# Attention scores in tiles of 64 keys x 2 heads, with the causal mask in spare operand rows

## The edit

A score tile now has 64 keys of two heads on its 128 partitions. `kb` holds the keys block-diagonally (48 rows: 3 terms x 2 heads x 8), `qm` the queries of both heads above each other, two rows the maxima, and the last 64 rows, otherwise zero, hold a pattern that adds -BIG to later keys when the diagonal block is multiplied with all 128 rows; the blocks behind it use 65 rows. The matmuls and vector instructions of the mask are gone. V has 64 keys of two heads on the partitions, with the heads in different columns. Exponentials cover 1024, 512 and 1024 columns for eight heads. `qm` and `kb` are buffered by sequence, not by pair. The order of heads in the weights, the layout of `qk_parts` and the V projection (64 tokens a tile) follow from this.

```diff
-        qk_dram = nc.dram_tensor("qk_parts", (PAIRS, 4, P, PT), F16, kind="Internal").ap()
+        qk_dram = nc.dram_tensor("qk_parts", (PAIRS, 2, 4, P, T), F16, kind="Internal").ap()
...
-        kp = [[sb(f"kp{i}{hh}", [P, G, PT], F16) for hh in range(HG)] for i in range(2)]
-        vp = [sb(f"vp{i}", [P, 2, H, CH]) for i in range(2)]
+        qm = [sb(f"qm{i}", [P, HP, T], F16) for i in range(2)]
+        kb = [sb(f"kb{i}", [P, HP, NKQ, 2, KQ], F16) for i in range(2)]
+        vp = [sb(f"vp{i}", [P, NKQ, HP, CH]) for i in range(2)]
...
+                sp.dma_start(qm[i][P - KQ:P].rearrange("p h t -> p (h t)"), a["qlate"]).then_inc(s_init, 16)
+                sp.dma_start(kb[i][P - KQ:P].rearrange("p h c s k -> p (h c s k)"), a["kpick"]).then_inc(s_init, 16)
+                sp.dma_start(kb[i][PR_ROWS:PR_ROWS + 2].rearrange("p h c s k -> p (h c s k)"), a["kown"]).then_inc(s_init, 16)
...
-            def load_main_operands(n, v):
+            def load_main_operands(n, b_):
                 for term, part in enumerate((Q_HI, Q_HI, Q_LO)):
-                    sp.dma_start(qm[v][32 * term:32 * term + 32], part_rows(n, part)).then_inc(qm_loaded[v], 16)
+                    r0 = 2 * DH * term
+                    dst = qm[b_][r0:r0 + 2 * DH].rearrange("r h t -> r (h t)")
+                    sp.dma_start(dst, pair_rows(n, b_, part)).then_inc(qm_loaded[b_], 16)
                 for term, part in enumerate((K_HI, K_LO, K_HI)):
-                    for hh in range(HG):
-                        r0 = 32 * term + DH * hh
-                        src = part_rows(n, part)[DH * hh:DH * hh + DH]
-                        sp.dma_start(kp[v][hh][r0:r0 + DH], src).then_inc(kp_loaded[v], 16)
+                    for s in range(2):
+                        r0 = 2 * DH * term + DH * s
+                        dst = kb[b_][r0:r0 + DH, :, :, s, :].rearrange("r h c k -> r (h c) k")
+                        src = pair_rows(n, b_, part)[DH * s:DH * s + DH].rearrange("r (e k) -> r e k", k=KQ)
+                        sp.dma_start(dst, src).then_inc(kb_loaded[b_], 16)
...
-                if within(n, 0, PAIRS - 1):
-                    need(sp, s1_ps, 8 * n)
-                    load_main_operands(n + 1, w)
-                if within(n, -1, PAIRS - 1):
-                    for b_ in range(2):
+                for b_ in range(2):
+                    if within(n, 0, PAIRS - 1):
+                        need(sp, s_ps, 3 * (STEPS * n + 2 * b_ + 2))
+                        load_main_operands(n + 1, b_)
+                    if within(n, -1, PAIRS - 1):
                         sp.wait_ge(mt_done, 2 * (n + 1) + b_ + 1)
...
+            def scores(b_, s, j):
+
+                pr = HP // 2 * s + j
+                for c, dst in ((0, bank(j % 3)[:, 0:T]), (1, bank(j % 3)[:, T:T + 192]), (3, bank(j % 3)[:, 448:512])):
+                    q0 = KQ * c
+                    ins = nc.tensor.matmul(dst[:, 0:KQ], kb[b_][:, pr, c].rearrange("p s k -> p (s k)"),
+                                           qm[b_][:, pr, q0:q0 + KQ], start=True, stop=True)
+                    if c < NKQ - 1:
+                        ins = nc.tensor.matmul(dst[:, KQ:T - KQ * c], kb[b_][0:OPEN_ROWS, pr, c].rearrange("p s k -> p (s k)"),
+                                               qm[b_][0:OPEN_ROWS, pr, q0 + KQ:T], start=True, stop=True)
+                return ins
...
+            def weighted_sum(q, b_, s):
+
+                for c in range(NKQ):
+                    for j in range(HP // 2):
+                        dst = bank(6)[CH * j:CH * j + CH, s * T + KQ * c:(s + 1) * T]
+                        off = {0: UNIT * j, 1: UNIT * j + T, 2: 4 * UNIT + 2 * KQ * j, 3: UNIT * j + 448}[c]
+                        ins = nc.tensor.matmul(dst, vp[b_][:, c, HP // 2 * s + j, :], pe_t[q][:, off:off + T - KQ * c],
+                                               start=(s == 0 and c == 0), stop=(s == 1 and c == NKQ - 1), skip_group_check=True)
+                return ins
...
+                for k in range(STEPS):
+                        need(pe, p_exp, 3 * m)
+                        scores(b_, s, 0)
+                        scores(b_, s, 1).then_inc(s_ps, 1)
+                    if ahead:
+                        max_task(n + 1, w, 4 * k, loads)
...
+                        scores(b_, s, 2).then_inc(s_ps, 1)
+                        weighted_sum((k - 1) % 2, pb, ps).then_inc(pv_step, 1)
...
+                        max_task(n + 1, w, 4 * k + 1, loads)
+                    if main:
+                        pe.wait_ge(p_exp, 3 * m + 1)
+                        scores(b_, s, 3)
+                        third_chunks(b_, s).then_inc(s_ps, 1)
...
-                    for t in range(TP):
-                        c = t % 2 * (D + NE)
-                        ins = nc.tensor.matmul(bank(4 + t // 2)[:, c:c + D + NE], xt[w][:, P * t:P * t + P], w_vr[:],
-                                               start=True, stop=True)
+                    for t in range(PT // KQ):
+                        c = t % 4 * VC
+                        for s in range(2):
+                            ins = nc.tensor.matmul(bank(4 + t // 4)[KQ * s:KQ * s + KQ, c:c + VC], xt[w][:, KQ * t:KQ * t + KQ],
+                                                   w_vr[:, s, :], start=True, stop=True)
...
-                        if t % 2 and vector_masks(n, k):
-                            nc.vector.scalar_tensor_tensor(out=s1, in0=cmask[:, None, :].to_broadcast([P, HG, P]), scalar=BIG, in1=s1,
-                                                           op0=ALU.mult, op1=ALU.add).then_inc(s1_masked, 1)
```

More of the change, by code:

```diff
@@ L53 @@
 KR_ROWS = TERMS * HG * DH
-M_ROWS = KR_ROWS + HG
+HP = H // 2
+PR_ROWS = 2 * TERMS * DH
+KQ = 64
+NKQ = T // KQ
+OPEN_ROWS = KQ + 1
+VC = HP * DH + 8
+STEPS = 4
+UNIT = 512
 CH = 32
@@ L78, in constants @@
     rope = np.stack([np.cos(ang), np.sin(ang)], axis=-1).reshape(T, DH).astype(np.float32)
[L79 to L80 removed]
     rows = np.arange(P)
+    rt = rope.T[rows // HP % DH]
+    sign = np.where(rows // HP % 2 == 0, -1.0, 1.0).astype(np.float32)[:, None]
     f = {}
@@ L90, in constants @@
     f["expert"] = np.tile(np.arange(NE * SPU) // SPU, (P, 1))
-    f["head_rows"] = np.stack([(rows < KR_ROWS) & (rows // DH % HG == hh) for hh in range(HG)], 1)
+    f["head_rows"] = np.stack([(rows < KR_ROWS) & (rows % 2 == hh // 2) & (rows // 16 % 2 == hh % 2) for hh in range(HG)], 1)
     f["eps"] = np.full((P, 1), EPS)
@@ L106, in constants @@
         "before": before,
-        "cmask": np.where(rows[:, None] > rows[None, :], -BIG, 0.0).astype(np.float16),
-        "big_id": (np.eye(P) * BIG).astype(np.float16),
+        "kpick": np.tile(pick, (1, HP * NKQ)).astype(np.float16),
+        "qlate": np.tile(late, (1, HP * NKQ)).astype(np.float16),
+        "kown": np.tile(own, (1, HP * NKQ)).astype(np.float16),
         "kmask": np.tile(kmask, (1, G * PT // CH)).astype(np.float16),
         "qhot": np.tile(np.eye(CH) * BIG, (1, G * NCH * HG)).astype(np.float16),
-        "kones": np.stack([np.where(np.arange(HG)[:, None] == hh, MSCALE, 0.0) * np.ones((1, G * PT)) for hh in range(HG)]).astype(np.float16),
     }, at
@@ L416, in _ @@
+            sp.wait_ge(s_init, 16 * 10)
             norm(15, 1, 7)
-            sp.wait_ge(parts_stored[0], 16)
+            sp.wait_ge(parts_stored[0], 32)
             load_max_operands(0, 0)
             norm(16, 0, 8)
-            sp.wait_ge(parts_stored[1], 16)
+            sp.wait_ge(parts_stored[1], 32)
             load_max_operands(1, 1)
             norm(17, 1, 8)
-            load_main_operands(0, 0)
+            for b_ in range(2):
+                load_main_operands(0, b_)
             norm(18, 0, 9)
-            sp.wait_ge(parts_stored[0], 16 * PAIRS // 2)
@@ L440, in attend @@
                     need(sp, scattered[v], 128 * hp)
-                    sp.dma_start(stage[v][:], xd[:, bass.ds(pair * TP, TP), :]).then_inc(stage_in[v], 16)
-                if within(n, 0, PAIRS - 1):
-                    need(sp, s1_ps, 8 * n)
-                    load_main_operands(n + 1, w)
-                if within(n, -1, PAIRS - 1):
-                    for b_ in range(2):
+                    sp.dma_start(stage[v], xd[:, bass.ds(pair * TP, TP), :]).then_inc(stage_in[v], 16)
+                for b_ in range(2):
+                    if within(n, 0, PAIRS - 1):
+                        need(sp, s_ps, 3 * (STEPS * n + 2 * b_ + 2))
+                        load_main_operands(n + 1, b_)
+                    if within(n, -1, PAIRS - 1):
                         sp.wait_ge(mt_done, 2 * (n + 1) + b_ + 1)
@@ L449, in attend @@
                         sp.wait_ge(m_out[b_], 16 * (n + 2))
[L450 to L454, removed]
+                        rows = m_dram[w, b_].rearrange("(r s g i) q -> s r (g i q)", r=2, s=2, g=G)
+                        dst = qm[b_][PR_ROWS:PR_ROWS + 2].rearrange("s (r g) t -> s r (g t)", r=2)
+                        sp.dma_start(dst, rows).then_inc(m_in[b_], 16)
```

(138 more changed lines are left out.)

272 lines of the change are left out of this document (111 added, 161 removed).

## The computation

```python
xn = layernorm(x)                                   # x: (32, 256, 128)
qkv = (xn @ Wqkv.T + bqkv).reshape(b, t, 16, 24).transpose(0, 2, 1, 3)
q, k, v = split(qkv, 3)                             # 16 heads of width 8
q = q * rope + rotate(q) * (1 - rope)               # k in the same way
att = einsum('bhtd,bhsd->bhts', q, k) / sqrt(8)
att = softmax(where(causal, att, -inf))
y = einsum('bhts,bhsd->bhtd', att, v)               # then @ Wproj.T + bproj
# top-2 routing, capacity 64 per expert and group; gelu(x @ wi) @ wo per expert
out = x + attention(xn) + experts(xn)
```

## Baseline

| | |
|---|---|
| median time | 594.32 us |
| the profiled execution: its span | 590.7 us |
| busy over the span: TensorE / its weight load | 88% / 65% |
| busy over the span: VectorE / ScalarE / GpSimd | 73% / 59% / 51% |
| norm stage, 34 to 60 us: TensorE / VectorE / GpSimd busy | 24.41 / 21.53 / 23.04 of 26 us |
| norm stage, 34 to 60 us: DMA engines | 71% busy, 214 GB/s |
| attention stage, from the loads of one pair (291.43 us) to those of the next (313.75 us) | 22.3 us |
| chain of waits that ended last: TensorE / DMA / GpSimd | 54% / 14% / 11% |

### Profiler output for the unedited kernel

One profiled execution on the slowest core, in us unless ns is written; L12 is line 12 of the kernel. 1 busy time (PEld: TensorE's weight loads), 2 busy tenths in 40 slices (PEclk: granted clock), 3 DMA queues, 4 the chain that ended last, 5 costly groups with the idle time before them and its releaser, 6 DMA issues.

```text
span 590.7 us, 19030 instructions
## 1 busy us (share of the span) xinstructions
PE 517.6 (88%) x6378; PEld 385.9 (65%) x6378; DVE 428.5 (73%) x1190; ACT 351.0 (59%) x792; POOL 300.8 (51%) x302
## 2 busy tenths in 40 slices
PE   3999996489989999999999999999999997987740
PEld 2554543367767777777777777777777765966530
DVE  3688886899969999998988889889898642222110
ACT  3677774236666766767667676676676684332200
POOL 6598886400006663362362352467777730665562
PEclk9999999569999999999999999999999999999985
DMA  5477775913524336245245245265362343878945
GB/s 182 140 220 211 234 220 142 251 50 81 128 68 82 93 94 165 71 112 162 72 113 158 61 121 157 63 148 132 106 162 63 103 119 96 182 153 190 243 71 155
DMA packets 108636, 79.35 MB, mean 134 GB/s; under 512 B 16173, under 2 KB 103423, under 8 KB 108400
## 3 DMA queue, kind: packets, MB, share of 16 engines
q1 hardware_dynamic: 99888, 74.46, 46.1%
q0 software_dynamic: 8704, 4.32, 5.3%
HBM read 50.71 MB, written 30.08 MB: 137 GB/s over the span
## 4 chain that ended last, share of the span: by engine, by line
PE 54%; DMA 14%; POOL 11%; issue 11%; DVE 3%; SPq 3%; ACT 1%; POOLq 1%; DVEq 0%; ACTq 0%
PE PS L673 14%; DMA sum_rows<-xn,meta_i 10%; PE PS L567 9%; PE PS L612 8%; PE PS L609 6%; POOL shared L1107 5%; PE PS L624 4%; PE PS L569 3%; POOL parts L1110 3%; PE PS L655 2%; PE PS L644 2%; PE PS L621 2%; DVE mx L1009 2%; POOL slot_rows L1170 2%; PE PS L650 1%
## 5 line engine op out<-in xcount | busy, mean ns | idle before, releaser
L1009 DVE TENSOR_REDUCE mx<-PS 128x4 f32<-128x1024 f32 (+7 forms) x256 | 186.1, 751 | 34.1 <-PE PS L569 32.0
L775 ACT ACTIVATE shared<-PS 128x1024 f32<-128x1024 f32 x128 | 131.0, 1023 | 51.3 <-PE PS L612 47.4
L1170 POOL DMA_INDIRECT slot_rows<-stage x128 | 126.8, 990 | 41.2 <-issue 39.1
L567 PE MATMUL PS<-kr,qbd 96*128 96x224 f16 (+6 forms) x896 | 109.1, 222 | 15.1 <-DVE qbd L895 8.5
L673 PE MATMUL PS<-shared,vp 128*32 128x256 f32 (+1 forms) x2048 | 109.8, 332 | 0.2 <-ACT shared L781 0.2
L569 PE MATMUL PS<-kr,qbd 128*128 128x32 f16 x1024 | 107.2, 182 | 0.0
L781 ACT ACTIVATE shared<-PS 128x512 f32<-128x512 f32 x128 | 76.2, 596 | 51.4 <-DVE PS L1002 47.1
L1117 POOL TENSOR_TENSOR shared<-shared,b_all 128x512 f32<-128x512 f32 x16 | 20.6, 1286 | 158.5 <-DMA shared<-x 158.4
L567 PEld LDWEIGHTS PS<-kr,qbd 96*128 96x128 f16 x896 | 80.6, 100 | 18.9 <-DVE qbd L895 8.7
L569 PEld LDWEIGHTS PS<-kr,qbd 128*128 128x128 f16 x1024 | 82.7, 98 | 1.3
L673 PEld LDWEIGHTS PS<-shared,vp 128*32 128x32 f32 x2048 | 53.7, 109 | 38.2 <-issue 8.2
(11 more groups left out here) (106 smaller groups left out, 766.5 us busy)
## 6 DMA issues: line engine op xcount, KB each, us to landing
qk_parts<-parts SPq DMA_DIRECT2D x16, 512.0 KB, 3.3
qb<-qk_parts SPq DMA_DIRECT2D x48, 128.0 KB
kr<-qk_parts SPq DMA_DIRECT2D x48, 128.0 KB
qm<-qk_parts SPq DMA_DIRECT2D x48, 128.0 KB
kp<-qk_parts SPq DMA_DIRECT2D x192, 32.0 KB
stage<-xd SPq DMA_DIRECT2D x16, 268.0 KB
x_in<-x SPq DMA_DIRECT2D x16, 256.0 KB, 3.2
xd<-xn SPq DMA_DIRECT2D x16, 256.0 KB, 3.3
```

The lines of the kernel that those rows point to most:

```text
L567: nc.tensor.matmul(view[:, g, 0:CH * i], qbd[b_][0:KR_ROWS, g, i].rearrange("p h q -> p (h q)"), kr[v][0:KR_ROWS, g, b_ * T:b_ * T + CH * ...
L775: nc.scalar.activation(p0[q].rearrange("p h t -> p (h t)"), bank(0, 2), ACT.Exp, scale=SCALE).then_inc(p0_exp, 1)
L1009: nc.vector.reduce_max(mx[:, b_, :, i], view[:, :, 0:CH * (i + 1)], AX).then_inc(mx_done, 1)
L1170: nc.gpsimd.indirect_dma_start(slot_dram, bass.IndirectOffsetOnAxis(ap=stage[v][:].bitcast(I32)[:, t, ROW + c:ROW + c + 1], axis=0), stage ...
```

## Forecast, written ahead of the run

TensorE was taken to bound the attention stage, 99.53 of 100 us busy. From 594 us, 38 us of gains over the pairs came off and 4 us of norm-stage loss went on: 560 us, range 543 to 582.

## On the chip

The kernel now needs 4.5% more time.

The changed kernel took 621.08 us (median of 4 runs, 619.05 to 623.12) beside 594.45 us for the kernel before on the same chip: a ratio of 1.0446, 95% interval 1.0408 to 1.0483, so 4.5% slower. The span of the profiled execution grew from 590.7 to 619.7 us.

The account below looks back on a forecast made before the run.

Parts of the forecast that it names:

- the sum itself: Whole kernel: 594 us, less 38 in the attention stage, plus 4 in the norm stage, gives 560 us.
- the pair to shrink by 3.1: Attention stage: ten plain pairs, 22.3 us each before, gain about 3.1 us each.
- The danger: Key loads in 128-byte pieces: packets and maxima taking three times as long make a pair 24 us, kernel about 620; slower 0.07.
- A step of eight heads: Attention stage: scores 1.1 us and V 1.3 us a step; TensorE saves some 1.1 us a step, 4.4 a pair.
- waits at score banks used twice: Attention stage: second use of score banks 0 and 1 waits for an exponential, giving back about 1.2 us a pair.
- The early pairs: Attention stage: the first two pairs, full of routing on VectorE, gain 1.5 us each.
- the norm stage, its stores and the loads of patterns: Norm stage loses 4 us through more and smaller V matmuls, 512-byte stores and larger pattern loads.
- The last pairs: Pairs 11 to 14, where GpSimd's 16 scatters take over 20 us a pair, gain about 1 us each.
- the 38 us that were expected in the attention stage: Attention stage: total gain of ten plain pairs, pairs 11 to 14 and the first two pairs.

## Afterwards

### Why the prediction was wrong

- **The main cause: issue time in SyncE's queue.** The kernel was forecast at 560 us and took 621.08. In the new layout the keys go to 128-byte pieces of the block-diagonal tile, 256 pieces in a load of 32 KB, and such a load takes 0.81 us to issue where one with 8 to 32 longer pieces takes 0.4 us. Twelve such loads make 4.7 of the 5.2 us that the queue issues longer in a pair; the loads of `qm`, twice as many, add 1.3, and other issues give 0.8 back. It issues for 17.6 us of a pair's 24.1, and 3.7 us more are its two waits for the maxima to land in DRAM. So it became the bound of the attention stage. Shown by the kernel with the keys written in runs of 4 KB (in the wrong columns, exponentials scaled down, so its result is not the reference's) and all else kept: a key load takes 0.39 us to issue, the pair 20.0 instead of 23.6 us, the kernel 576.77 instead of 621.08 us. Shown a second time with every small piece kept: with the maxima sent ahead of the loads, so that the queue works while they land, a pair took 21.6 us and the kernel 599.28 us. What in the queue needs the time for each piece, and whether it is held up while the DMA engines take the pieces, no run separates.

- **The step that failed** is the sum itself: it took TensorE as the bound of a pair, checked VectorE, ScalarE and GpSimd beside it, and left out the time that the queue of SyncE needs to issue the transfers. Before, that queue issued for 12.4 us of 22.3 and had about 4.6 us of waits for VectorE in each pair (40.9 us in nine pairs). The change took 5.2 us more of issuing and wanted the pair to shrink by 3.1, together 8.3 where 4.6 were to spare. The slack stood in the trace before: 4.99 us for 12 key loads, beside waits of 40.9 us in 200 us.

- **The danger was seen, at the wrong place and too small a chance.** The prediction named the 128-byte pieces as its strongest way to a slower kernel and put the result there at 620 us, with 0.07 for slower. That this is near the measured 621 is luck, for it priced the pieces as packets in the DMA engines, 44 ns each (the mean over all packets), 8 us of all engines a pair, and had them take three times as long. Between the kernels with short and with long runs a packet more cost one engine 5.4 ns (140888 packets in 47.0% of 619.7 us, 93272 with the same bytes in 48.0% of 573.3 us, on 16 engines), 1.0 us of all 16 a pair, and the engines were 44% and 42% busy between 200 and 400 us, less than before (48% and 43%). The waits for the maxima to land were no longer with short runs (31.5 us in 17) than with long ones (31.9 in 18). The Trainium skill, "DMA: Bandwidth & Descriptors", section "Issuing engines are not separate DMA queues", says that initiating transfers on several engines saves only the initiating time, "which is usually small relative to the DMA itself". Here one such time, 0.81 us, is below the 2.5 us to landing that the page of the changed kernel has for a load of 128 KB, but 12 of them stand one behind the other in a pair, and their sum counted. And moved to ScalarE the issuing cost more than it saved: with half of the key loads issued there, the kernel took 645.98 us in its fastest execution.

- **What was right: the compute, nearly.** A step of eight heads was to save TensorE 1.1 us, 4.4 us a pair (the prediction's own terms, 2.0 + 1.6 us before and 1.1 + 1.3 us after, give 1.2 a step), and 1.2 us a pair were given back for waits at score banks used twice. V takes 1.23 us. With the keys in long runs TensorE is busy for 92.4% of a pair of 20.0 us, that is 18.5 us, where it had no gap in the 22.5 us before: 4.0 less. It is idle for the other 1.5 us, so the size of the wait was near, but its place was not: 14.0 us of idle time between 200 and 400 us, 0.7 us twice a pair, end with ScalarE's copy of the operand of the output projection, which comes behind an exponential of 1.02 us, and none is put down to the score banks. So a pair takes 19.8 to 20.0 us where 22.3 less 3.1, 19.2, was forecast.

- **The early pairs and the edges were too bright.** Even with the queue relieved by long runs, the first three periods took 74.3 us (137.72 to 212.00) against 71.8 before (131.84 to 203.62); a gain had been forecast for them. For the norm stage, its stores and the loads of patterns 4 us were expected, and the first residual load of the changed kernel came 8.3 us later (140.15 against 131.84). A norm pass takes 5.64 instead of 5.41 us (TensorE's V matmuls of a pass go from 0.93 us to 1.15 us), and from the first pattern load to the issue behind them it is 14.45 us (89.25 to 103.70) instead of 11.05 (85.90 to 96.95). The first maxima are ready at 124.1 us but leave at 133.85, behind twelve issues of key loads (118.36 before). TensorE's granted clock stays at 0.50, the lower of its two levels (1.2 GHz), until about 145 us instead of about 129.

- **The last pairs**, where GpSimd issues 16 scatters a pair, were forecast right in kind, a gain of about 1 us each: with long runs the last three periods took 65.8 us (391.93 to 457.73), 21.9 each, against 22.5 before, 0.5 to 0.6 less. So of the 38 us that were expected in the attention stage, 22 came when the queue was relieved (341.7 to 320.0 us for 15 periods); as the change was made, the stage lost 19.

### What to carry to other kernels

Cost a change of layout in the queue that issues its transfers as well as in the engines: add up, for one period, all issue times and the waits that stand between them in program order, and compare with the period that you hope for. A block-diagonal operand that is loaded by DMA in short pieces paid per piece in issue time here, though the bytes stayed the same and the DMA engines were hardly busier. When an engine is to get faster, look for the in-order queue whose slack was smaller than the gain; and do not move issues to an engine that the chain of waits passes through.

### What the runs showed of the hardware that was not expected

- The time that SyncE needs to issue a load of 32 KB depends on the number of pieces: 0.39 us for 8 runs of 4 KB, 0.42 us for 32 runs of 1 KB (the kernel before), 0.81 us for 256 runs of 128 bytes. Between the first and the last that is (0.81 - 0.39) / 248 = 1.7 ns for each further piece; whether it is a straight line no run shows. 128 KB in 64 runs of 2 KB took 0.44 us (1.31 for three). Issued by ScalarE, the load of 256 pieces took 0.78 us, during which ScalarE began nothing else.
- 3072 pieces of 128 bytes a pair left the DMA engines hardly busier: 47.0% of the span, 48.0% of a shorter one with runs of 4 KB, which comes to 5.4 ns of one engine for each packet more.
- TensorE's granted clock fell after long gaps: in the changed kernel it was busy for 1.02 us of the 4 us from 320 to 324, and the granted clock was 0.50 (1.2 GHz) from 324 to 328, with TensorE busy throughout, and 1.00 again from 330. In stretches of 100 us it was 0.96 and 0.92 with the queue as the bound and 1.00 in both with the keys in long runs. Since the queue waited for TensorE only 1.3 us in the 200 us, the lower clock is not likely to have lengthened the pairs there; no run separates it.
